# A gated expert layer: the split of a unit's tile moved from ScalarE and GpSimd to GpSimd and VectorE

## The edit

The cast of a unit's tile to its high half goes from ScalarE's queue to GpSimd's, at the same slot, with all its waits. The subtraction that gives the low half goes from GpSimd's queue to VectorE's, at the same slot, between the storing copy of an older unit and the product of the next one.

```diff
@@ GpSimd, slot() @@
-                v = began(T, LOW)
+                v = began(T, HIGH)
                 if v:
                     n = v.n % 4
-                    pool.wait_ge(ghi_done, v.n + 1)
-                    pool.tensor_tensor(hid_lo[:, n], tile[:, v.n % 2], hid_hi[:, n], ALU.subtract).then_inc(glo_done, 1)
+                    pool.wait_ge(g_done, v.n + 1)
+                    if v.n >= 4:
+                        old = UNITS[v.n - 4]
+                        if old.routed and not old.late:
+                            pool.wait_ge(y_stored[n], old.stored)
+                        else:
+                            pool.wait_ge(y_ps, hid_free(old))
+                    else:
+                        pool.wait_ge(down_stored[n], 16 * len(range(n, EX, 4)))
+                    pool.tensor_copy(hid_hi[:, n], tile[:, v.n % 2]).then_inc(ghi_done, 1)
@@ ScalarE, slot() @@
-                v = began(T, HIGH)
-                if v:
-                    n = v.n % 4
-                    act.wait_ge(g_done, v.n + 1)
...
-                    act.copy(hid_hi[:, n], tile[:, v.n % 2]).then_inc(ghi_done, 1)
@@ VectorE, slot() @@
+                v = began(T, LOW)
+                if v:
+                    n = v.n % 4
+                    dve.wait_ge(ghi_done, v.n + 1)
+                    dve.tensor_tensor(hid_lo[:, n], tile[:, v.n % 2], hid_hi[:, n], ALU.subtract).then_inc(glo_done, 1)
                 v = began(T, PROD)
```

## What the kernel has to compute

```python
x = x + tanh(g_xattn[0]) * film_from_text(layernorm(x), ctx_1024)      # tanh over 1024 x 77 x 256 per sequence
x = x + tanh(g_ffn[0]) * (layernorm(x) @ (W + lora).T + b)
x = x + tanh(g_xattn[1]) * attention(layernorm(x), ctx_1024)           # 16 heads, 77 keys
...
h = jnp.einsum('td,edf->etf', x, gate_w)
u = jnp.einsum('td,edf->etf', x, up_w)
y = jnp.einsum('etf,efd->etd', jax.nn.silu(h) * u, down_w)
routed = jnp.einsum('etd,te->td', y, combine)
sh = jax.nn.silu(x @ sh_gate_w) * (x @ sh_up_w) @ sh_down_w
x = x + tanh(g_ffn[1]) * (routed + sh)
```

## The kernel as it stood

| what | value |
|---|---|
| median of 3 runs | 1622.37 us (1619.36 to 1628.02) |
| profiled execution, its own time | 1625.92 us |
| span of its profile | 1624.2 us |
| TensorE busy | 1311.8 us (81%) |
| ScalarE (ACT) busy | 1083.5 us (67%) |
| VectorE (DVE) busy | 952.8 us (59%) |
| GpSimd (POOL) busy | 592.9 us (37%) |
| granted TensorE clock, mean | 0.914 |

### Its profile

The page is one execution under the profiler, slowest core; times in us unless marked ns, Lnnn a source line. Parts: engine busy times, 40 slices in busy tenths (PEclk is TensorE's granted clock), DMA queues, the critical chain, the costliest instruction groups (busy, mean ns, idle before and its releaser), DMA issues.

```text
span 1624.2 us, 34593 instructions
## 1 busy us (share of the span) xinstructions
PE 1311.8 (81%) x11876; PEld 764.9 (47%) x11876; DVE 952.8 (59%) x2315; ACT 1083.5 (67%) x1781; POOL 592.9 (37%) x557
## 2 busy tenths in 40 slices
PE   5766776876669999988999899888997887697860
PEld 2211331342226554755465546544566576376650
DVE  7895456438833775388537774794448866022323
ACT  3999786967578799876887997765993342132220
POOL 2100121031634121425541545256235554725526
PEclk9778897997889999999999999998999998699995
DMA  6654302310123343343524554433346645459964
GB/s 195 220 194 117 91 1 78 92 52 27 62 88 79 111 118 85 112 120 109 156 80 114 160 143 118 125 112 130 79 119 161 189 110 154 145 160 220 251 190 120
DMA packets 228148, 202.55 MB, mean 125 GB/s; under 512 B 117099, under 2 KB 185875, under 8 KB 227987
## 3 DMA queue, kind: packets, MB, share of 16 engines
q1 hardware_dynamic: 215699, 166.78, 37.5%
q0 software_dynamic: 12288, 33.57, 6.7%
HBM read 107.49 MB, written 67.63 MB: 108 GB/s over the span
## 4 chain that ended last, share of the span: by engine, by line
PE 42%; DVE 23%; ACT 20%; issue 8%; POOL 4%; another core or an unknown queue 1%; DMA 1%; POOLq 0%; DVEq 0%; ACTq 0%; SPq 0%
ACT tanh_tiles L1177 16%; PE psF L949 7%; PE psE L796 5%; PE psE L798 4%; PE psE L797 4%; PE psY L796 3%; PE psY L798 2%; PE psY L797 2%; PE psF L802 2%; PE psF L796 2%; DVE stats L1348 2%; DVE xn L1374 2%; POOL work L782 1%; PE psF L797 1%; PE psF L798 1%
## 5 line engine op out<-in xcount | busy, mean ns | idle before, releaser
L1177 ACT ACTIVATE tanh_tiles<-feat,text_bias 128x512 f32<-128x512 f32 x1232 | 774.8, 713 | 93.7 <-DVE feat L1542 64.0
L949 PE MATMUL psF<-tanh_tiles,wslide 128*32 128x512 f32 x2464 | 378.0, 665 | 63.1 <-ACT tanh_tiles L1177 61.4
L734 POOL TENSOR_TENSOR hid<-tile,hid 128x512 f16<-128x512 f32 x128 | 149.2, 1166 | 415.9 <-ACT hid L1196 415.4
L1566 DVE TENSOR_TENSOR tile<-tile,psE 128x512 f32<-128x512 f32 x128 | 87.5, 683 | 204.3 <-PE psE L798 70.2
L1196 ACT CAST hid<-tile 128x512 f16<-128x512 f32 x128 | 78.5, 613 | 145.7 <-DVE tile L1566 114.5
L782 POOL TENSOR_TENSOR work<-work 128x512 f16<-128x512 f32 (+1 forms) x80 | 95.1, 1193 | 215.4 <-DVE work L1701 215.4
L796 PE MATMUL psE<-xg,gate_hi 128*128 128x128 f16 x768 | 145.9, 223 | 18.0 <-issue 12.2
L755 POOL DMA_INDIRECT xs_rows<-xs,slot_i x128 | 128.0, 1000 | 81.6 <-issue 71.8
L796 PE MATMUL psE<-xg,up_hi 128*128 128x128 f16 x768 | 148.2, 223 | 10.5 <-issue 9.7
L796 PE MATMUL psY<-down,hid 128*128 128x256 f16 x512 | 143.9, 281 | 13.6 <-issue 9.6
L798 PE MATMUL psE<-xg,up_lo 128*128 128x128 f16 x768 | 148.0, 223 | 8.0 <-issue 7.9
(11 more groups left out here) (301 smaller groups left out, 2847.6 us busy)
## 6 DMA issues: line engine op xcount, KB each, us to landing
down<-down_split SPq DMA_DIRECT2D x208, 256.0 KB
y_rows<-hid SPq DMA_DIRECT2D x54, 256.0 KB
xs_rows<-peakT SPq DMA_DIRECT2D x24, 512.0 KB, 6.5
y_rows<-tanh_tiles SPq DMA_DIRECT2D x42, 256.0 KB
down_split<-hid SPq DMA_DIRECT2D x18, 256.0 KB, 3.0
xscan<-in_x SPq DMA_DIRECT2D x8, 512.0 KB, 5.1
x<-in_x SPq DMA_DIRECT2D x8, 512.0 KB, 5.1
w_lin<-w_split SPq DMA_DIRECT2D x15, 256.0 KB
```

The lines of the kernel that those rows point to most:

```text
L734: pool.tensor_tensor(hid_lo[:, n], tile[:, v.n % 2], hid_hi[:, n], ALU.subtract).then_inc(glo_done, 1)
L949: last = pe.matmul(psF[32 * j:32 * j + 32, RHO, :], wslide[:, c, 31 - g:63 - g], tanh_tiles[:, st.at(SETS, 2 * g + c) % HRING, j], start=g ...
L1177: act.activation(tanh_tiles[:, n % HRING, j], feat[:, c], ACT.Tanh, bias=text_bias[:, c, col:col + 1]).then_inc(h_ready, 1)
L1566: dve.tensor_tensor(tile[:, n], tile[:, n], psE[:, (2 * v.n + 1) % 3], ALU.mult).then_inc(g_done, 1)
```

## Timing with the edit

The kernel now needs 0.97% more time.

| | median us | ratio to before, 95% interval |
|---|---|---|
| before | 1626.13 (1619.36 to 1630.55) | 1 |
| after | 1641.3 (1637.73 to 1645.46) | 1.0097 [1.0077, 1.0118] |
| after, measured once more, beside its own runs of before (1626.68) | 1641.86 (1640.14 to 1645.52) | 1.0088 [1.0065, 1.011] |

The kernel became slower by 15 us, where 5 us less had been forecast. Six of the experiments ran on a chip where the kernel before took 1618.3 to 1618.8 us: the cast alone, the subtraction alone, the fill in place of the subtraction, the subtraction behind the product, and the two with idle work. The last three ran on a chip where it took 1626.7 us: the same kernel once more, the subtraction later, and GpSimd alone relieved.

A forecast was written before the change was run, and what follows sets the result against it. The prediction took no engine alone to bound the kernel, the chain changing hands within each step. It summed 1622 - 16 + 20 - 9 = 1617 us, with a range of 1598 to 1640 us.

The forecast's parts named there:

- The term for VectorE: VectorE's queue: 128 added subtractions of 0.692 us, 88.6 us in all, at its 23% of the chain cost 20 us.
- the two gains for ScalarE: ScalarE's queue: 78.9 us of casts removed at a 20% share give 16 us; the 114.5 us product wait removed gives 9 us.
- GpSimd is relieved by some 78 us that hardly lie on the path: GpSimd's queue: 128 subtractions of 1.159 us give way to casts of about 0.55 us; no gain or cost was counted.
- The stall that was named as the way to a slower kernel: VectorE waits for GpSimd's cast behind scatters; some 20 units stalled 1 us each, without decoupling gain, give 1646 us.

The follow-up runs named there:

- GpSimd alone relieved: The kernel before, with GpSimd's subtraction replaced by a fill of the low half with zeros, still on GpSimd; 1631.59 us, ratio 1.003 [1.0008, 1.0052].

## Looking back

### Why the prediction was wrong

**The main cause.** The measured outcome, 15 us slower, is a gain of 6 us from the cast and a loss of 20 us from the subtraction. With the cast alone given to GpSimd the kernel took 0.9965 of the time before; with both moved it took 1.0088 to 1.0097. The quotient of the two is 1.012 to 1.013, 20 us, and that is what giving the subtraction to VectorE costs on top of the moved cast. The two ratios come from different chips, each beside its own runs of the kernel before.

**The term for VectorE was right in size, partly by luck.** The forecast put 88.6 us of subtractions at VectorE's 23% share of the chain and got 20 us. They took 95.4 us, and 20 us were lost. The way was only partly the one forecast. A fill of 0.27 us in place of the subtraction of 0.75 us, with the same waits, brought the ratio from 1.0097 to 1.0041, so 60.6 us less on VectorE gave 9 us back, and all of it is worth an estimated 14 us in this arrangement. In another arrangement, with the cast left on ScalarE and GpSimd kept busy, the same subtractions cost 5.5 us in all.

**The step that failed is the sum of the two gains for ScalarE.** The forecast counted 16 us for the casts that leave it (78.9 us at a share of 20%) and 9 us for the wait for VectorE's product (114.5 us) that it would be rid of, 25 us together. With the cast alone moved, 6 us were measured (the interval allows 2 to 9). The forecast change was 5 us faster and the measured one 15 us slower; of these 20 us, 19 lie here. ScalarE's wait for the product did vanish, but its instructions wait for other things as well: the wait for TensorE's gate product rose from 51.6 to 112.6 us in that version, and the one for the low half from GpSimd from 9.5 to 66.5 us. In the kernel after, its busy time fell by 69 us while the chain's share on it fell from 20% to 19% of the span. A share of the chain says what was on the path, not that the path gets shorter by it: where another engine is just behind, it takes over.

**"GpSimd is relieved by some 78 us that hardly lie on the path" priced the relief at nothing, and it costs.** The relief was 66 us, as a cast took 0.649 us on average and not 0.55. GpSimd's queue also carries the indirect transfers, and with less work between them they go out more densely: from 460 us to TensorE's last matmul, no unbroken row (starts less than 1.9 us apart) was longer than 6 transfers before, and the changed kernel has rows of up to 18. In those stretches TensorE's matmuls start 0.7 us apart or more in place of 0.06, without a releaser, which means that the profile shows nothing that they wait for. With only GpSimd's subtraction shortened, 82 us less work and nothing added, the kernel took 1.003 [1.0008, 1.0052] of the time, 5 us more. The strongest case is the subtraction alone moved to VectorE: 1698 us, of which 74 us went away when GpSimd was given 160 us of useless work. In the changed kernel the idle time of TensorE without a releaser (0.3 us and more at a time) was 61.7 us, against 51.5 before and 28.2 with the cast alone moved. How much of the 15 us it carries is not shown.

**The stall that was named as the way to a slower kernel** was VectorE's wait for the cast behind the scatters. It is there, 29.1 us in 22 waits, and with some 20 units stalled by 1 us each the forecast named 1646 us, near the 1641 measured. But when the subtraction was put one slot later, that wait fell to 5.1 us and the kernel got 8.7 us slower, for ScalarE and TensorE then waited for the low half. And the forecast of 1646 us left out that GpSimd's relief costs. So that the number came near does not show that this stall made the loss.

**What stays open.** The 20 us can't be cut into parts that add up. 14 us for VectorE's time is an estimate in proportion, and in a version with the cast on ScalarE and GpSimd kept as busy as before, the subtraction on VectorE cost 5.5 us in all. Keeping GpSimd busy in the changed kernel halved TensorE's idle time without a releaser, to 29.2 us, but the time stayed, on another chip, at a ratio of 1.0084 [1.0062, 1.0106], while VectorE's wait for the cast grew to 76.5 us. A third candidate is the low half itself, which is done 6.8 us after the product on average, against 5.1 us before. Putting the subtraction one slot later made it 10.5 us and cost 8.7 us. No run separates the three.

### What to carry to other kernels

- Before counting an engine's saved time by its share of the chain, look at what its next instructions wait for: here 25 us counted so came to 6, as other waits of the same engine grew by more than the removed one.
- When work leaves the queue that also issues indirect transfers, compare how long the unbroken rows of transfers become, and look for matmuls that start late with no releaser while they do.
- Try the parts of a change alone. Here the cast alone is faster than either the kernel before or the full change (0.9965 against 1 and 1.0097), and the subtraction alone is nearly 5% slower.

### What the hardware showed that was not expected

**TensorE held up while GpSimd sends indirect transfers.** Of the idle times of 0.3 us and more ahead of its matmuls that the profile calls issue, most lie within 1.3 us of one of GpSimd's scatters and gathers (45.0 of 51.5 us before, 53.4 of 61.7 after). Their total is largest where the rows of transfers that start less than 1.9 us apart are longest (counted from 460 us to TensorE's last matmul): 28.2 us with the cast alone moved (rows of up to 6), 51.5 before (6), 61.7 after (18), 128.2 with the subtraction alone moved (28), 47.2 with idle work added to that (6). A long row is not enough: from 445 to 451 us of the kernel before, inside a row of 15, TensorE's 512-column matmuls started 0.22 us apart without such a wait. What holds TensorE up is not in the profile. The profile does list instruction queues of their own (108 packets, 1.77 MB on one of them), which the Trainium skill explains in "Runtime: NRT & Kernel Launch", Instruction fetch mechanics: an engine's sequencer fetches its instructions through a DMA queue of its own while it works. And the Trainium skill's "DMA: Bandwidth & Descriptors", Issuing engines are not separate DMA queues, says that transfers of all issuing engines run on the same 16 DMA engines and interleave. An instruction fetch that comes late behind the scatters is one guess; no run here shows it.

**VectorE and GpSimd slow each other.** The subtraction on VectorE took 0.683 us as a median, but up to 1.655 us, 0.746 as a mean. GpSimd's own subtractions of 512 columns in the attention part took 1.197 us before, 1.275 after, and 1.191 with VectorE's subtraction replaced by the fill, which has no input. This agrees with the Trainium skill, "SBUF — State Buffer", Who interferes with whom, which says that a VectorE instruction with two inputs in SBUF contends with a GpSimd instruction that reads SBUF. Over GpSimd's 64 subtractions it is 5 us of its time.
